# A coupled GRU and oscillator recurrence: the products of the recovery sums move from GpSimd to ScalarE, and VectorE's clip, square and cube take an operand in PSUM

**Profiler page.** The page is one execution under the profiler, slowest core; times in us unless marked ns, Lnnn a source line. Parts: engine busy times, 40 slices in busy tenths (PEclk is TensorE's granted clock), DMA queues, the critical chain, the costliest instruction groups (busy, mean ns, idle before and its releaser), DMA issues.

```text
span 3837.5 us, 283786 instructions
## 1 busy us (share of the span) xinstructions
PE 3432.1 (89%) x115469; PEld 3184.2 (83%) x115469; DVE 2881.2 (75%) x17626; ACT 1870.0 (49%) x14495; POOL 2035.7 (53%) x7721
## 2 busy tenths in 40 slices
PE   8988998999999989999999998998999998999977
PEld 4478888888888888888888888888888888888853
DVE  2077777777777777777777777777777777777766
ACT  3245555555555555555555555555555555555543
POOL 0045555555555555555555555555555555555532
PEclk9998888888888888888888888888888888888778
DMA  3000000000000000000000000000000000000001
GB/s 121 22 24 1 1 1 1 1 1 1 1 1 1 1 1 1 1 1 1 1 1 1 1 1 1 1 1 1 1 1 1 1 1 1 1 1 1 1 1 44
DMA packets 9333, 23.44 MB, mean 6 GB/s; under 512 B 556, under 2 KB 600, under 8 KB 8792
## 3 DMA queue, kind: packets, MB, share of 16 engines
q1 hardware_dynamic: 8832, 19.92, 1.4%
q10 hardware_dynamic: 88, 0.02, 0.0%
HBM read 15.75 MB, written 4.19 MB: 5 GB/s over the span
## 4 chain that ended last, share of the span: by engine, by line
PE 80%; DVE 14%; issue 4%; ACT 1%; DVEq 0%; DMA 0%; ACTq 0%; POOL 0%
PE psum L1065 43%; PE psum L1045 31%; PE psum L1017 4%; DVE qnext L811 4%; DVE tpart L771 3%; DVE zdiff L739 2%; PE psum L1165 1%; DVE h L747 1%; DVE psum L811 0%; DVE sq L781 0%; DVE wih L884 0%; DVE q L820 0%; ACT tpart L517 0%; DVE wih L938 0%; DVEq L810 0%
## 5 line engine op out<-in xcount | busy, mean ns | idle before, releaser
L1065 PE MATMUL psum<-tpart,cpl 128*128 128x32 f16 x65536 | 2046.6, 180 | 346.6 <-DVE tpart L771 342.9
L1065 PEld LDWEIGHTS psum<-tpart,cpl 128*128 128x128 f16 x65536 | 1853.8, 98 | 450.4 <-DVE tpart L771 402.0
L1045 PE MATMUL psum<-hpart,whh 128*128 128x32 f16 x49152 | 1507.1, 181 | 7.6 <-DVE hpart L702 7.6
L1045 PEld LDWEIGHTS psum<-hpart,whh 128*128 128x128 f16 x49152 | 1381.2, 99 | 8.5 <-issue 6.2
L517 ACT ACTIVATE tpart<-psum 128x8 f16<-128x8 f32 x3072 | 525.0, 179 | 1127.0 <-DVE psum L811 1045.4
L771 DVE SCALAR_TENSOR_TENSOR tpart<-tfull,tpart 128x8 f16<-128x8 f32 x4096 | 735.1, 183 | 192.9 <-ACT tfull L519 162.6
L811 DVE TENSOR_REDUCE psum<-psum 128x8 f32<-128x24 f32 x3072 | 535.3, 189 | 401.2 <-PE psum L1065 241.3
L389 POOL TENSOR_TENSOR term<-coef,qhat 128x48 f32<-128x48 f32 (+1 forms) x1024 | 276.4, 270 | 511.1 <-ACT qhat L524 510.0
L519 ACT ACTIVATE tfull<-psum 128x8 f32<-128x8 f32 x3072 | 510.0, 175 | 0.0
L401 POOL TENSOR_TENSOR pn<-sums,qhat 128x16 f32<-128x16 f32 x511 | 113.4, 222 | 558.2 <-ACT qhat L524 558.2
L524 ACT ACTIVATE qhat<-psum 128x16 f32<-128x16 f32 x1536 | 324.3, 211 | 0.0
(11 more groups left out here) (148 smaller groups left out, 3602.4 us busy)
## 6 DMA issues: line engine op xcount, KB each, us to landing
xrow<-in_x_dram SPq DMA_DIRECT2D x4, 1024.0 KB, 11.3
out_dram<-space SPq DMA_DIRECT2D x16, 256.0 KB, 2.0
wih<-in_L_cond_W_ih_dram SPq DMA_DIRECT2D x3, 1024.0 KB, 9.6
space<-in_L_cond_W_hh_dram SPq DMA_DIRECT2D x1, 3072.0 KB, 18.7
space<-in_L_cond_coupling_dram SPq DMA_DIRECT2D x1, 1024.0 KB, 19.2
xrow<-in_cond_dram SPq DMA_DIRECT2D x1, 1024.0 KB, 4.8
wih<-in_L_cond_Wk_dram SPq DMA_DIRECT2D x1, 1024.0 KB, 5.4
wih<-in_L_cond_Wo_dram SPq DMA_DIRECT2D x1, 1024.0 KB, 7.7
```

The lines of the kernel that those rows point to most:

```text
L1045: mm = pe.matmul(gate_out[part][:, :, :, col:col + B], whh[:, w, k, n * P:(n + 1) * P], copies_in(hpart[:, k, :, :]), start=(col == 0 and ...
L1065: mm = pe.matmul(stage_out[a][:, :, :, col:col + B], cpl[:, w, k, n * P:(n + 1) * P], copies_in(tpart[:, s % 2, k, :, :]), start=(col == 0 ...
```

**Timings so far.**

| | busy us | share | instructions |
|---|---|---|---|
| PE (TensorE matmul) | 3432.1 | 89% | 115469 |
| PEld (weight load) | 3184.2 | 83% | 115469 |
| DVE (VectorE) | 2881.2 | 75% | 17626 |
| ACT (ScalarE) | 1870.0 | 49% | 14495 |
| POOL (GpSimd) | 2035.7 | 53% | 7721 |

**Reference program.**

```python
# layer 0: GRU, one step per time index
r = sigmoid(i_r + h_r); z = sigmoid(i_z + h_z); n = tanh(i_n + r * h_n)
h = (1.0 - z) * n + z * h
# layer 1: FitzHugh-Nagumo network, a Runge-Kutta step of four stages per time index
def _derivative(q, p, drive, coupling, bias):
    dq = q - q ** 3 / 3.0 - p + drive + tanh(q) @ coupling.T + bias
    dp = EPSILON * (q + ALPHA - BETA * p)
    return dq, dp
...
q_next = clip(q + DT / 6.0 * (dq1 + 2 * dq2 + 2 * dq3 + dq4), -CLAMP, CLAMP)
p_next = clip(p + DT / 6.0 * (dp1 + 2 * dp2 + 2 * dp3 + dp4), -CLAMP, CLAMP)
# layer 2: block attention and a layer norm; layer 3: linear sampling along one axis
```

**Modification.** GpSimd's products with the tile `coef` go. ScalarE writes each product by itself, a copy with a constant scale: four of phat, four of q1, and three, two and one of the new q of stages 0, 1 and 2. GpSimd adds them. ScalarE also scales the drive, a multiplication that GpSimd did. On VectorE, `cub`, the square of stage 0 and two new tiles, `clipped` and `lowest`, lie in a PSUM bank that only VectorE writes and reads. The clip is made twice, into PSUM (`clipped`) and into SBUF (`q1`), each with the lower bound from `lowest`; the square multiplies one by the other. In stage 2 ScalarE writes the product ahead of the square. The diff leaves out the renamed semaphores, the tables of GpSimd's coefficients and a register load.

```diff
@@ -125,18 +125,15 @@
         tfull = sb("tfull", [P, KB])
         tpart = sb("tpart", [P, 2, K, 2, B], fp16)
         sq = sb("sq", [P, 4, KB])
-        cub = sb("cub", [P, KB])
-        qhat = sb("qhat", [P, 4, KB])
         phat = sb("phat", [P, KB])
         x1 = sb("x1", [P, 2, KB])
         uscaled = sb("uscaled", [P, KB])
         uhat = sb("uhat", [P, KB])
         drive0 = sb("drive0", [P, KB])
         pn = sb("pn", [P, KB])
-        sums0 = sb("sums0", [P, 4, KB])
+        pterm = sb("pterm", [P, 4, KB])
         sums = sb("sums", [P, 4, KB])
-        term = sb("term", [P, 4, KB])
-        coef = sb("coef", [P, 4, 4, KB])
+        qterm = sb("qterm", [P, 4, 4, KB])
         scol = sb("scol", [P, KB])
         bhat = sb("bhat", [P, KB])
         clampc = sb("clampc", [P, 2])
...
@@ -165,6 +162,8 @@
             return psum[:, first:first + 2 * stride].rearrange("p (s c) -> p s c", c=stride)[
                 :, :, 0:COPIES * between].rearrange("p s (r c) -> p r s c", c=between)
         stage_base = psum[:, bank:2 * bank].rearrange("p (a c) -> p a c", a=HALVES)[:, :, 0:HC]
+        scratch_at = bank + 2 * HC
+        cub, square0, clipped, lowest = [psum[:, scratch_at + i * KB:scratch_at + (i + 1) * KB] for i in range(4)]
         stage3 = [triple(0, half), triple(bank + half, half)]
         stage_out = [copies_out(0, half, KB), copies_out(2 * bank, half, KB)]
         Z_AT, Z_STRIDE = 4 * bank + 112, 400
...
@@ -342,21 +337,14 @@
                     pool.wait_ge(x2_ready, t_next - 1)
                 pool.tensor_tensor(x1[:, t_next % 2, :], xT_all[:, t_next + 1, :, :].rearrange("p k b -> p (k b)"), h[:, :],
                                    ALU.add).then_inc(x1_ready, 1)
-                pool.wait_ge(x1_ready, v)
-                pool.tensor_tensor(uscaled[:, :], x1[:, t_next % 2, :], scol[:, :], ALU.mult).then_inc(uscaled_ready, 1)
                 pool.wait_ge(uscaled_ready, v)
                 pool.tensor_tensor(uhat[:, :], uscaled[:, :], bhat[:, :], ALU.add).then_inc(uhat_ready, 1)
 
-            def start_sums(v):
+            def first_drive(v):
 
                 pool.wait_ge(uhat_ready, v)
                 pool.wait_ge(phat_ready, v)
                 pool.tensor_tensor(drive0[:, :], uhat[:, :], phat[:, :], ALU.subtract).then_inc(drive0_ready, 1)
-                pool.tensor_tensor(sums0[:, :, :], coef[:, 0, :, :],
-                                   phat[:, :].unsqueeze(1).broadcast_to([P, 4, KB]), ALU.mult).then_inc(psum_p_ready, 1)
-                pool.wait_ge(psum_p_ready, v)
-                pool.tensor_tensor(sums0[:, 0:3, :], sums0[:, 0:3, :],
-                                   uhat[:, :].unsqueeze(1).broadcast_to([P, 3, KB]), ALU.add).then_inc(sums0_ready, 1)
 
             def new_x(t):
 
...
@@ -368,41 +356,37 @@
             pool.wait_ge(cpl_ready, 1)
 
             next_drive(1, 0)
-            start_sums(1)
+            first_drive(1)
 
             def step(t):
 
                 now, tail = t + 1, t + 2
 
-                pool.wait_ge(q1_ready, now)
-                pool.tensor_tensor(term[:, :, :], coef[:, 1, :, :],
-                                   q1[:, :].unsqueeze(1).broadcast_to([P, 4, KB]), ALU.mult).then_inc(term_ready[0], 1)
+                pool.wait_ge(pterm_ready, now)
+                pool.tensor_tensor(pterm[:, 0:3, :], pterm[:, 0:3, :],
+                                   uhat[:, :].unsqueeze(1).broadcast_to([P, 3, KB]), ALU.add).then_inc(sums0_ready, 1)
+                pool.wait_ge(qterm_ready[0], now)
                 pool.wait_ge(sums0_ready, now)
-                pool.wait_ge(term_ready[0], now)
-                pool.tensor_tensor(sums[:, :, :], sums0[:, :, :], term[:, :, :], ALU.add).then_inc(sums_ready[0], 1)
+                pool.tensor_tensor(sums[:, :, :], pterm[:, :, :], qterm[:, 0, :, :], ALU.add).then_inc(sums_ready[0], 1)
                 if t >= 1:
                     new_x(t - 1)
 
                 for s in (1, 2):
-                    pool.wait_ge(qhat_ready[s], now)
+                    pool.wait_ge(qterm_ready[s], now)
                     pool.wait_ge(sums_ready[s - 1], now)
-                    pool.tensor_tensor(term[:, s:4, :], coef[:, 1 + s, s:4, :],
-                                       qhat[:, s, :].unsqueeze(1).broadcast_to([P, 4 - s, KB]),
-                                       ALU.mult).then_inc(term_ready[s], 1)
-                    pool.wait_ge(term_ready[s], now)
-                    pool.tensor_tensor(sums[:, s:4, :], sums[:, s:4, :], term[:, s:4, :],
+                    pool.tensor_tensor(sums[:, s:4, :], sums[:, s:4, :], qterm[:, s, s:4, :],
                                        ALU.add).then_inc(sums_ready[s], 1)
                     if s == 1 and tail <= T:
                         next_drive(tail, now)
 
                 if tail <= T:
-                    pool.wait_ge(qhat_ready[3], now)
+                    pool.wait_ge(qterm_ready[3], now)
                     pool.wait_ge(sums_ready[2], now)
-                    pool.tensor_tensor(pn[:, :], sums[:, 3, :], qhat[:, 3, :], ALU.add).then_inc(pn_ready, 1)
+                    pool.tensor_tensor(pn[:, :], sums[:, 3, :], qterm[:, 3, 3, :], ALU.add).then_inc(pn_ready, 1)
                     pool.wait_ge(pn_ready, now)
                     pool.tensor_scalar(phat[:, :], pn[:, :], clampc[:, 0:1], clampc[:, 1:2],
                                        ALU.min, ALU.max).then_inc(phat_ready, 1)
-                    start_sums(tail)
+                    first_drive(tail)
 
             for t in range(T):
                 step(t)
...
@@ -505,7 +491,32 @@
                 act.activation(tpart[:, 0, a * HK:(a + 1) * HK, 0, :], condT[:, a * HK:(a + 1) * HK, :], ACT.Tanh)
                 act.activation(tfull[:, a * HC:(a + 1) * HC], first[:, a * HC:(a + 1) * HC], ACT.Tanh).then_inc(tanh0_ready, 1)
 
-            coef_p = recovery_sums()[3][4]
+            sums_of = recovery_sums()
+
+            def stage_terms(s):
+
+                for r in range(s + 1, 4):
+                    ins = act.activation(in_halves(qterm[:, s + 1, r, :]), qt, ACT.Copy, scale=STEP[s] * sums_of[r][s + 2])
+                ins.then_inc(qterm_ready[s + 1], 1)
+
+            def first_terms(v):
+
+                act.wait_ge(phat_ready, v)
+                for r in range(4):
+                    ins = act.activation(pterm[:, r, :], phat[:, :], ACT.Copy, scale=sums_of[r][0])
+                ins.then_inc(pterm_ready, 1)
+                act.wait_ge(q1_ready, v)
+                for r in range(4):
+                    ins = act.activation(qterm[:, 0, r, :], q1[:, :], ACT.Copy, scale=STEP[3] * sums_of[r][1])
+                ins.then_inc(qterm_ready[0], 1)
+
+            def scaled_drive(v):
+
+                act.wait_ge(x1_ready, v)
+                act.activation(uscaled[:, :], x1[:, (v - 1) % 2, :], ACT.Copy, scale=k_c).then_inc(uscaled_ready, 1)
+
+            first_terms(1)
+            scaled_drive(1)
 
             def step(t):
                 now, tail, gru = t + 1, t + 2, t + 3
...
@@ -518,14 +529,19 @@
                                        ACT.Tanh, scale=k_stage[s])
                         act.activation(tfull[:, a * HC:(a + 1) * HC], arg, ACT.Tanh,
                                        scale=k_stage[s]).then_inc(tanh_ready[s][a], 1)
-                    if s < 3:
-                        act.activation(sq[:, s + 1, :].rearrange("p (a c) -> p a c", a=HALVES), qt, ACT.Square,
+                    if s < 2:
+                        act.activation(in_halves(sq[:, s + 1, :]), qt, ACT.Square,
                                        scale=k_stage[s]).then_inc(sq_ready[s + 1], 1)
-                        act.activation(qhat[:, s + 1, :].rearrange("p (a c) -> p a c", a=HALVES), qt, ACT.Copy,
-                                       scale=STEP[s] * (coef_p if s == 2 else 1.0)).then_inc(qhat_ready[s + 1], 1)
-                    else:
+                        stage_terms(s)
+                    if s == 2:
+                        stage_terms(s)
+                        act.activation(in_halves(sq[:, s + 1, :]), qt, ACT.Square,
+                                       scale=k_stage[s]).then_inc(sq_ready[s + 1], 1)
+                    if s == 3:
                         if gru < T:
                             h_high(gru + 1, gru)
+                        if tail <= T:
+                            first_terms(tail)
                         act.wait_ge(q1_ready, tail)
                         if t >= 1:
                             act.wait_ge(x2_ready, t)
...
@@ -533,6 +549,8 @@
                     if s == 1 and gru <= T:
                         gate_input(gru, tail)
                         sigmoid_r(gru)
+                    if s == 1 and tail <= T:
+                        scaled_drive(tail)
                     if s == 2 and gru <= T:
                         candidate(gru)
                         sigmoid_z(gru)
...
@@ -778,18 +796,21 @@
             def square(v):
 
```

(39 more changed lines are left out.)

**Forecast.** TensorE was taken to bound the 512 recurrent steps, with a hole in each and a smaller one after it. Gains of 0.05 plus 0.06 us a step made 56 us: 3844 to 3788, shaded to 3790 us, range 3755 to 3835.

**Outcome.** The edit saved 2.6% of the run time.

The changed kernel takes 3741.36 us (median of 4 runs, 3739.69 to 3741.6) against 3843.76 us for the kernel before: ratio 0.9735, 95% interval 0.9718 to 0.9752. That is 102 us less, 0.20 us a step, nearly twice the 54 us that were forecast, and outside the range.

The account below looks back on a forecast made before the run.

Parts of the forecast that it names:

- the 54 us that were forecast: Whole kernel: from 3844 us to 3790 us, shaded from 3788; chance of being faster 0.79.
- the large hole: TensorE's wait from the end of stage 3 to stage 0's first operand, 0.68 us a step; 0.05 us expected back.
- a stretch at clock 0.50 beside one at 1.00: Gate products behind stage 1, 0.85 us, compared with the like stretch behind stage 0, 0.96 us.
- the 56 us that the prediction added up: Sum over 512 steps: 0.05 plus 0.06 us a step, giving 3788 us.
- the small hole: TensorE behind stage 0: 0.11 us because VectorE's chain is late; shortening it by 0.1 to 0.2 us removes most.
- the split of tanh: VectorE, ending TensorE's wait before stage 0: 0.23 us beside GpSimd's product over phat, 0.17 later; 0.05 us back.
- the stretch before stage 3's sums: Before stage 3's sums, where VectorE is the limit: stays as it is.
- That GpSimd's products had to go: An experiment's theory: with GpSimd's products kept, VectorE's operands in PSUM alone leave 3844 us, within 15, clock near 0.85.
- covered by VectorE's waits for TensorE: Stages 1 and 2: the cube comes one or two ScalarE operations later, inside VectorE's waits for TensorE.
- The strongest way to be slower: Extra clip delays second half of stage 0's split by over 0.05 us; 0.1 us lost gives 3870 us; slower 0.13.

Follow-up runs that it names:

- VectorE's part alone: The kernel before with the clip made twice, and clip, square and cube with one operand in PSUM, GpSimd's products kept: 3740.03 us, ratio 0.9735.

**Why the prediction was wrong.**

**The main cause.** The kernel got 102 us faster, and about half of that is TensorE's clock, the other half a shorter chain of work on VectorE. Before, the granted clock was at its lower level, 1.2 GHz, for 37% of the weight loads of the recurrence, mostly in the four middle blocks of a step, after the holes at the step's start; after the change for 7%. With 24 matmuls a step put into the large hole of the kernel before, which nothing reads and which change nothing else, the clock stayed at 2.4 GHz, and the time fell from 3840.6 to 3780.7 us: 60 us for the clock alone. The same filling took the changed kernel from 3741.4 to 3728.8 us. So the clock's loss was 60 us and is 13 now, by this measure, and the 52 us between the two filled kernels are what the change brings without the clock. Of 102 us some 47 to 50 are the clock and some 52 the chain.

**That the clock was left out: the step that failed.** The prediction took TensorE's pace as given and had no term for the clock, though it quoted a stretch at clock 0.50 beside one at 1.00. A block of 32 loads and matmuls takes 0.85 us at the low level and 0.80 us at the full one. That looks like nothing for half the clock, but in 65% of the steps some four blocks stood at the low level, and such a step took 6.90 us against 6.69 for the others. The granted clock came back when the two holes of a step shrank from 993 ns in all to 865; it came back too in the kernels with one part of the change, with 914 and 931 ns. The sum of the holes does not give the share at the low level by itself, which was 7% with 865 ns, 4% with 914 and 3% with 931. What the chip asks for is not known from these runs. Beside the 56 us that the prediction added up, the clock is 47 to 50 us more and the small hole 26 more, the large hole is 17 less, and some 13 are given back behind stages 1 and 2: about 100 us, and 102 were measured.

**The small hole: right mechanism, wrong size.** The prediction said that VectorE's chain through clip, square, cube and base is late, that it leaves a hole behind the gate products of stage 0, and that the change shortens it by 0.1 to 0.2 us. The way from TensorE's restart to the start of the base shrank from 0.87 to 0.77 us. Of its terms, clip and square were put at 0.17 to 0.2 us each with an operand in PSUM and took 0.23 and 0.24, and the second clip starts 0.14 us after the first, within the 0.1 to 0.17 us that it was to cost. But the hole was sized at 0.11 us, by taking 0.85 us, a block at the low clock, from 0.96 us at the full one. At the same clock the block without a hole takes 0.80 us: the hole was 0.167 us and fell to 0.056. That is 57 us in 512 steps where the sum had 0.06 us a step, 31 us.

**The large hole: the local effect was right, its place on the path was not.** The prediction wanted 0.05 us from the split of tanh, which ran beside a product of GpSimd. The split did fall from 0.23 to 0.17 us, and the way from stage 3's first sum to TensorE's restart, medians from the trace, from 0.83 to 0.78 us. But the prediction also said that the stretch before stage 3's sums stays as it is, and it did not: the first sum starts 0.81 us after the start of stage 3's products, where it was 0.78. An operation of VectorE ahead of it, the argument of the GRU's candidate, grew from 0.235 to 0.285 us in the mean, and in most steps it now ends 31 ns behind the end of an addition of GpSimd. With VectorE's part alone both numbers stayed at 0.235 and 0.78; that the one causes the other was not tried by itself. The hole shrank by 17 ns only.

**That GpSimd's products had to go: half right.** With ScalarE's products alone and VectorE as it was, the kernel took 3736.7 us; with VectorE's operands in PSUM alone and GpSimd as it was, 3740.0 us. Each part is enough. Taking the products away brought the square from 0.36 to 0.23 us; putting one operand into PSUM brought it to 0.24 with the products still there. The clip went from 0.28 to 0.23 only by the new form; without it, and with GpSimd idle, it took 0.29. In the kernel before, the square's record ends 30 ns behind the end of GpSimd's product in 465 of 470 steps; with one operand in PSUM it ends 124 ns ahead of it. The Trainium skill, page "SBUF — State Buffer", section "SBUF: two separate sides", says that a VectorE operation with two SBUF inputs and a GpSimd operation that reads SBUF lock each other out of a shared port pair. By that rule either side can resolve the clash; the traces agree for the square, with these numbers, and for the base of stage 0, which takes 0.29 us with two SBUF inputs beside GpSimd's addition and 0.18 us with `cub` in PSUM.

**Why the two parts do not add up.** The prediction had one sum for the whole change and did not ask what each part is worth alone. The clock can be won back only once. At full clock, which the 24 extra matmuls give, VectorE's operands in PSUM alone brought 58 us, ScalarE's products alone 50 and both 52; their intervals overlap, so the order among them is not shown, but the parts plainly do not add up to 108. They act in part at the same place and in part at different ones. Seen in the filled kernels' traces, VectorE's part takes 99 ns a step from the stretch with the small hole, 11 from the block of stage 0 and next to nothing from the large hole. ScalarE's products alone take only 36 ns there, because GpSimd's addition now falls on a base with two SBUF inputs; they take 29 from the large hole and 36 from the block of stage 0, where there is no second clip. Both together take 108 from the small hole's stretch, 21 from the large hole and 6 from stage 0's block, and give 25 back in the gate products behind stages 1 and 2. Neither part alone gives back more than 2 ns there. The cube of stage 1 waits in the changed kernel for three products on ScalarE where it waited for one; the prediction called this covered by VectorE's waits for TensorE. With ScalarE's products alone next to nothing is lost there, so these waits are not the whole reason, and what else it takes stays open.

**The strongest way to be slower.** It was that the second clip would push the second half of stage 0's split past its place. It does come later in the chain: with ScalarE's products and one clip, the block of stage 0 takes 834 ns, with two clips 866, where it was 870. So 0.03 us a step are lost there against a single clip, and none against the kernel before, where this split took 0.25 us and now takes 0.16.

**What to carry to other kernels.**

Compare stretches of a profile only at the same granted clock: a hole sized against a block at the low clock is too small, and here by a third. Where a kernel bound by TensorE has holes in each step and a clock below 1, price the clock as a term of its own from the same block at both levels, and try cheap filler matmuls in the hole: here 24 a step brought 60 us to the kernel before with no other change, and 13 to the changed one. When two remedies cure the same clash between VectorE and GpSimd, measure each alone before doing both: here 58 and 50 us made 52 together, and either part alone gives the time of the whole change, 3740.0 and 3736.7 us against 3741.4.

**What was unexpected of the hardware.**

- At half the clock a block of 32 weight loads with N = 32 matmuls is only 6% slower, 0.85 against 0.80 us, and yet this made 60 us of 3841.
- Holes that differ little go with very different clocks: with 993 ns of holes in a step of 6.83 us the clock was low for 37% of the weight loads, with 931 ns in 6.62 us for 3%, and with 865 ns in 6.62 us for 7%.
- One PSUM operand took VectorE's square (128x16, fp32) from 0.36 to 0.24 us beside a running GpSimd product. With both operands in SBUF it ended 30 ns behind that product, though in all but four of these steps its own record starts first, by less than 0.05 us.
